# Causal attention stage: the triangle mask on the row-maximum scores moves from TensorE to VectorE, the output bias from TensorE to GpSimd

### What does this kernel compute?

```python
scores = jnp.einsum('bhqd,bhkd->bhqk', q, k) * scale
causal = jnp.triu(jnp.ones((s, s), dtype=bool), k=1)
scores = jnp.where(causal[None, None], -jnp.inf, scores)
attn = jax.nn.softmax(scores, axis=-1)
out = jnp.einsum('bhqk,bhkd->bhqd', attn, v)
out = out.transpose(0, 2, 1, 3).reshape(b, s, E)
return out @ wo + bo
# caller:
h = h + _L1_attn_ref(_layernorm(h, axis=-1), ...)
h = h + _L1_ffn_ref(_layernorm(h, axis=-1), ...)
```

### Which lines change?

In the causal stage, the matmul that added the triangle to the diagonal block of each score tile goes away. Each tile's scores are written right-aligned in their bank, so that the three diagonal blocks stand in the same columns; when all three tiles of a head are there, VectorE adds the triangle (`after`, made by GpSimd at the stage's start) to all three blocks in one instruction, waits for it, and then takes the three row maxima. The mask of the second, transposed scores stays on TensorE. The matmul of one row that added the output bias to each tile of the output projection goes away; GpSimd adds the bias to `h` in the projections' stage, after the layer norm has read it.

```diff
+    if causal:
+        after_set = sm("_after_set")
+        after = sb("_after", [TP, TP])
...
+            if causal:
+                nc.gpsimd.memset(after[:, :], 0.0).then_inc(after_set, 1)
+                pool.wait_ge(after_set, 1)
+                nc.gpsimd.affine_select(after[:, :], after[:, :], [[-1, TP]], ALU.is_ge, -1e30, base=0,
+                                        channel_multiplier=1).then_inc(after_set, 1)
...
                     w = TP * (j + 1) if causal else S
-                    mm = nc.tensor.matmul(p_s[:, j, 0:w], qst[...], kst[...],
-                                          start=True, stop=not causal, skip_group_check=causal)
-                    if causal:
-                        mm = nc.tensor.matmul(p_s[:, j, TP * j:w], t.identb[0:TP, 0:TP], t.above[:, 0, :],
-                                              start=False, stop=True, skip_group_check=True)
-                    mm.then_inc(s_made, 1)
+                    nc.tensor.matmul(p_s[:, j, 512 - w:512], qst[...], kst[...],
+                                     start=True, stop=True).then_inc(s_made, 1)
...
+                if causal:
+                    dve.wait_ge(s_made, NT * (NH * n + h + 1))
+                    diagonal = p_s[:, :, 512 - TP:512]
+                    nc.vector.tensor_tensor(diagonal, diagonal, after[:, :].unsqueeze(1).to_broadcast([TP, NT, TP]), ALU.add).then_inc(s_masked, 1)
+                    dve.wait_ge(s_masked, NH * n + h + 1)
                 for j in range(NT):
                     w = TP * (j + 1) if causal else S
-                    dve.wait_ge(s_made, NT * (NH * n + h) + j + 1)
-                    nc.vector.tensor_reduce(nmax[:, j, h:h + 1], p_s[:, j, 0:w], AX_X, ALU.max, negate=True).then_inc(s_max, 1)
+                    if not causal:
+                        dve.wait_ge(s_made, NT * (NH * n + h) + j + 1)
+                    nc.vector.tensor_reduce(nmax[:, j, h:h + 1], p_s[:, j, 512 - w:512], AX_X, ALU.max, negate=True).then_inc(s_max, 1)
...
             for j in (0,) if k == self.OUT else (1, 2):
-                nc.tensor.matmul(self.p_three[:, j, :], self.one_row[:, :], t.bo[0:1, :], start=True, stop=False)
                 for c in range(2):
-                    mm = nc.tensor.matmul(..., start=False, stop=(c == 1))
+                    mm = nc.tensor.matmul(..., start=(c == 0), stop=(c == 1))
...
                 for w in range(2):
                     cut[w].second(pool, n)
+                pool.wait_ge(xf.xn_ready, n + 1)
+                settle(pool, t)
+                h = t.h[:, ds(NT * n, NT), :]
+                nc.gpsimd.tensor_tensor(h, h, t.bo[:, :].unsqueeze(1).to_broadcast([TP, NT, D]), ALU.add).then_inc(biased, 1)
+                pool.wait_ge(biased, n + 1)
```

More of the change, by code:

```diff
@@ L693, in attention_beside @@
     stack_loaded, ones_set = sm("_stack_loaded"), sm("_ones_set")
-    s_made, s_max = sm("_s_made"), sm("_s_max")
+    s_made, s_masked, s_max = sm("_s_made"), sm("_s_masked"), sm("_s_max")
     max_cut, max_stored, max_loaded = sm("_max_cut"), sm("_max_stored"), sm("_max_loaded")
@@ L837, in scores @@
                     w = TP * (j + 1) if causal else S
-                    mm = nc.tensor.matmul(p_s[:, j, 0:w], qst[0:KROWS, ds(n % ring, 1), h, TP * j:TP * j + TP].rearrange("p a n -> p (a n)"),
-                                          kst[0:KROWS, ds(n % ring, 1), h, 0:w].rearrange("p a n -> p (a n)"),
-                                          start=True, stop=not causal, skip_group_check=causal)
-                    if causal:
-                        mm = nc.tensor.matmul(p_s[:, j, TP * j:w], t.identb[0:TP, 0:TP], t.above[:, 0, :],
-                                              start=False, stop=True, skip_group_check=True)
-                    mm.then_inc(s_made, 1)
+                    nc.tensor.matmul(p_s[:, j, 512 - w:512], qst[0:KROWS, ds(n % ring, 1), h, TP * j:TP * j + TP].rearrange("p a n -> p (a n)"),
+                                     kst[0:KROWS, ds(n % ring, 1), h, 0:w].rearrange("p a n -> p (a n)"),
+                                     start=True, stop=True).then_inc(s_made, 1)
             def shifted_scores(n, h, tiles):
@@ L1019, in _ @@
             dve.wait_ge(ones_set, 4)
+            if causal:
+                dve.wait_ge(after_set, 2)
             batch(0, *stages(0))
@@ L1378, in begin @@
         self.before32, self.before = tile("before32", [TP, TP]), tile("before", [TP, TP], BF16)
-        self.ones, self.one_row = tile("ones", [TP, 128], BF16), tile("one_row", [1, TP])
+        self.ones = tile("ones", [TP, 128], BF16)
         self.stats, self.mv = tile("stats", [TP, NT, 6]), tile("mv", [TP, NT, 2])
@@ L1426, in pool_begin @@
         nc.gpsimd.iota(self.first_u[:, :], [[CAP1, E1]], base=0, channel_multiplier=1).then_inc(self.filled, 1)
-        fills = ((self.ones, 1.0), (self.one_row, 1.0), (self.taken_before, 0.0), (self.chosen, 3e38), (self.plain, 1.0))
+        fills = ((self.ones, 1.0), (self.taken_before, 0.0), (self.chosen, 3e38), (self.plain, 1.0))
         for n, (tile, value) in enumerate(fills):
@@ L1494, in tensor @@
             for j in (0,) if k == self.OUT else (1, 2):
-                nc.tensor.matmul(self.p_three[:, j, :], self.one_row[:, :], t.bo[0:1, :], start=True, stop=False)
                 for c in range(2):
-                    mm = nc.tensor.matmul(self.p_three[:, j, :], self.xT[:, c, TP * j:TP * j + TP], t.wo[:, c, :], start=False, stop=(c == 1))
+                    mm = nc.tensor.matmul(self.p_three[:, j, :], self.xT[:, c, TP * j:TP * j + TP], t.wo[:, c, :], start=(c == 0), stop=(c == 1))
             if k == self.SUM:
@@ L1569, in vector_begin @@
         dve.wait_ge(self.loaded, 16 * len(self.loads))
-        dve.wait_ge(self.filled, 7)
+        dve.wait_ge(self.filled, 6)
         nc.vector.tensor_copy(self.before[:, :], self.before32[:, :]).then_inc(self.prepared, 1)
@@ L1911, in rotary_qkv @@
     rope_ready, high_ready, v_made, v_ready = sm("rope_ready"), sm("high_ready"), sm("v_made"), sm("v_ready")
+    biased = sm("biased")
     w_c = sb("w_c", [128, 2, 128])
```

### Where does the old version spend its time?

The page is one execution under the profiler, slowest core; times in us unless marked ns, Lnnn a source line. Parts: engine busy times, 40 slices in busy tenths (PEclk is TensorE's granted clock), DMA queues, the critical chain, the costliest instruction groups (busy, mean ns, idle before and its releaser), DMA issues. The chain is left out here.

```text
span 2211.1 us, 38279 instructions
## 1 busy us (share of the span) xinstructions
PE 1780.3 (81%) x10643; PEld 1271.9 (58%) x10644; DVE 895.1 (40%) x2738; ACT 597.4 (27%) x1426; POOL 580.3 (26%) x512
## 2 busy tenths in 40 slices
PE   8916659999998538996675689999999829999997
PEld 6713324555554318886343466666666529888886
DVE  5604446767774212332574454545552301111111
ACT  1102205444444102221231233333333102111111
POOL 2312210444445543544112001111011221111111
PEclk9855558889998768998786589999998769999999
DMA  4333473444440009998456342233110065555654
GB/s 112 126 117 80 102 89 40 66 47 47 47 47 9 9 9 251 270 268 195 106 102 120 44 58 52 46 57 55 26 34 20 22 255 164 157 171 165 174 163 106
DMA packets 206568, 222.71 MB, mean 101 GB/s; under 512 B 58487, under 2 KB 180745, under 8 KB 197924
## 3 DMA queue, kind: packets, MB, share of 16 engines
q1 hardware_dynamic: 156052, 198.27, 37.2%
q0 software_dynamic: 50448, 23.61, 7.3%
HBM read 159.61 MB, written 78.57 MB: 108 GB/s over the span
## 5 line engine op out<-in xcount | busy, mean ns | idle before, releaser
L932 ACT ACTIVATE a_probs<-a_pt 111x333 f32<-111x333 f32 (+2 forms) x768 | 280.4, 401 | 449.5 <-PE a_pt L859 237.5
L970 DVE TENSOR_REDUCE a_nmax<-a_ps 111x1 f32<-111x333 f32 (+2 forms) x768 | 299.5, 440 | 231.2 <-PE a_ps L842 132.3
L855 PE MATMUL a_pt<-a_qst,a_kst 99*111 (+3 forms) x768 | 224.2, 336 | 51.6 <-DMA a_qst<-rowmax 29.6
L1117 POOL DMA_INDIRECT disp<-a_r_row_now,a_r_slots x144 | 195.6, 1359 | 231.1 <-ACT a_r_row_now L1236 151.8
L838 PE MATMUL a_ps<-a_kst,a_qst 96*111 (+3 forms) x768 | 211.4, 353 | 55.2 <-DMA a_kst<-split 53.1
L855 PEld LDWEIGHTS a_pt<-a_qst,a_kst 99*111 (+1 forms) x768 | 108.9, 145 | 205.1 <-issue 132.5
L2161 PE MATMUL e_ph<-e_xT,e_w 128*128 128x128 f32 x1568 | 188.5, 280 | 23.6 <-DMA e_w2s<-in_ew 17.5
L2161 PEld LDWEIGHTS e_ph<-e_xT,e_w 128*128 128x128 f32 x1568 | 184.7, 195 | 31.9 <-issue 27.0
L2171 PE MATMUL e_py<-e_w2s,e_g 128*128 x784 | 180.1, 383 | 12.8 <-ACT e_g L2208 11.4
L838 PEld LDWEIGHTS a_ps<-a_kst,a_qst 96*111 (+1 forms) x768 | 113.6, 150 | 106.8 <-issue 23.2
L2171 PEld LDWEIGHTS e_py<-e_w2s,e_g 128*128 128x128 f32 x784 | 145.4, 190 | 37.0 <-issue 19.3
(11 more groups left out here) (292 smaller groups left out, 2566.6 us busy)
## 6 DMA issues: line engine op xcount, KB each, us to landing
e_w<-in_ew SPq DMA_DIRECT2D x49, 1024.0 KB, 5.8
e_w<-in_w SPq DMA_DIRECT2D x64, 352.0 KB
a_qst<-split SPq DMA_DIRECT2D x192, 83.2 KB, 3.5
a_kst<-split SPq DMA_DIRECT2D x192, 83.2 KB, 4.5
e_w<-in_w SPq DMA_DIRECT2D x64, 176.0 KB
disp<-empty SPq DMA_DIRECT2D x8, 1284.0 KB, 8.3
e_x<-disp SPq DMA_DIRECT2D x64, 160.5 KB, 4.3
e_w2s<-in_ew SPq DMA_DIRECT2D x8, 1024.0 KB, 14.6
```

The lines of the kernel that those rows point to most:

```text
L855: mm = nc.tensor.matmul(p_t[:, bank, q0:S], kst[:, ds(n % ring, 1), h, TP * i:TP * i + TP].rearrange("p a n -> p (a n)"), qst[:, ds(n % ri ...
L932: nc.scalar.activation(probs[h % (2 * NGROUP)][:, i, q0:S], p_t[:, (NT * h + i) % n_banks, q0:S], ACT.Exp).then_inc(exp_made, 1)
L970: nc.vector.tensor_reduce(nmax[:, j, h:h + 1], p_s[:, j, 0:w], AX_X, ALU.max, negate=True).then_inc(s_max, 1)
L1117: self.nc.gpsimd.indirect_dma_start(t.disp0, bass.IndirectOffsetOnAxis(ap=self.slots[:, j, k:k + 1], axis=0), self.row_now[:, j, :], None, ...
```

### How long did it take before?

| | before |
|---|---|
| median of 3 runs | 2213.6 us (2206.53 to 2216.94) |
| profiled execution's own time | 2212.96 us |
| span of the profile | 2211.1 us |
| TensorE (PE) busy | 1780.3 us, 81% |
| weight loads (PEld) busy | 1271.9 us, 58% |
| VectorE (DVE) busy | 895.1 us, 40% |
| ScalarE (ACT) busy | 597.4 us, 27% |
| GpSimd (POOL) busy | 580.3 us, 26% |
| granted TensorE clock, mean | 0.841 |

### What happened to the run time?

New time over old: 0.9958, so close to no change.

The changed kernel takes 2204.2 us (median of 20 runs, 2196.38 to 2220.93); the kernel before, over 20 runs, 2215.86 us. The ratio is 0.9958, 95% interval 0.9944 to 0.9972: 0.4% faster, some 9 us, where 27 us were forecast. Ratios compare the fast runs of two kernels, so they can differ a little from the ratio of the medians. The profiled execution has a span of 2199.0 us at a mean granted clock of 0.830 (before 2211.1 us at 0.841).

A forecast was written before the change was run, and what follows sets the result against it. TensorE was taken to set the pace in the steady causal stage, busy 47.2 of 50 us. Terms: -40 (masks 30, bias 10) + 10 waits + 2 first batch + 1 GpSimd = -27 us, so 2186 us, range 2166 to 2210.

The forecast's parts named there:

- The direction: Whole kernel: forecast to become faster, by 27 us; chance 0.80 for faster, 0.07 for slower.
- A change within 0.5%: Whole kernel: the case that its time stays within 0.5% of the kernel before; chance 0.13.
- the mask half: Causal stage: removing 384 mask matmuls gives about 30 us; waits take back 10, the first batch about 2.
- the bias half: Output projection: removing the bias matmuls gives 10 us; GpSimd's eight additions in the projections' stage cost 1 us.
- Three mask matmuls give back 0.27 us a head, 30 us: Causal stage, TensorE: 3 x 0.09 us a head, counted for 112 of 128 heads, about 30 us gained.
- VectorE's delay returns as 10 us of waits: Causal stage: VectorE's other work comes some 0.6 us later; part returns as TensorE waits, taken as 10 us.
- The delay of 0.6 us in every head: Strongest contrary case: full delay before TensorE's next wait in 112 heads costs 67 us, about 2240 us; slower 0.07.
- the stage's first batch: VectorE and TensorE alternate: a head grows from 1.2 to about 2.3 us, 17 us; store slack hides all but about 2.
- The addition: VectorE, causal stage: one 111 x 333 addition a head, priced at 0.50 us, fits in VectorE's idle half.
- GpSimd's addition of the bias: Projections' stage: eight additions of 111 x 768 fall mostly into GpSimd's idle time; cost 1 us.
- The bias matmuls give back 10 us: Steady causal stage, TensorE: 24 bias matmuls hold at most 16 us; with their overlap, 10 us gained.
- the ceiling read from the matmuls' busy time: Bias matmuls on TensorE: 12 fill 8.2 us of a stretch, so 24 hold at most 16 us.

### Why the prediction had the sign and missed the size

The direction was right and 2204.2 us lies in the range, the size was not: 27 us were forecast and 9 measured, a third. A change within 0.5%, which is what came, had been given a chance of 0.13. The direction was luck in part: the mask half had been forecast to give 18 us (30 less 10 and 2 of waits) and it cost 9 to 15, and the bias half, forecast at 9, gave 19.

**The main cause.** The change is two changes. Moving the bias to GpSimd alone made the kernel 19 us faster (ratio 0.9915). Moving the mask to VectorE alone made it slower (ratio 1.0068, 15 us; the medians differ by 2 us only), and on top of the moved bias it took the ratio from 0.9915 to 0.9958, 9 us. The mask half earned nothing for two reasons: the matmuls that it removes were almost free, and VectorE's addition makes TensorE wait and spend more time at its lower clock. The mean granted clock of the whole execution has a median of 0.832 over the 20 runs of the changed kernel, 0.841 and 0.843 over the 44 of the kernel before and 0.8425 over the 10 with the bias alone moved.

**"Three mask matmuls give back 0.27 us a head, 30 us": this step failed.** It took the 0.09 us from the start of a mask matmul to the start of the next one for its price. In the stage's loop (five of the eight samples) the score matmuls take their addresses from registers, and weight loads of successive score tiles start 0.22 us apart with a mask matmul between them or without. The stretch of a head's scores, from the first of them to the next other matmul, went from 0.68 to 0.62 us, not to 0.41. With the loop of TensorE written out the same stretch is 0.45 us with masks and 0.29 without, so three mask matmuls would be worth 0.16 us a head there. Leaving the mask matmuls out with nothing in their place made the kernel 13 us faster (6 to 20), not 30.

**"VectorE's delay returns as 10 us of waits": too small.** With the bias moved in both, a kernel with VectorE's addition and the mask matmuls stands at 0.9989 and one with the mask matmuls alone at 0.9915, so the addition costs about 16 us. Part of it is a longer handover. While the second sample's scores are made beside the first one's shifted scores, TensorE has little other work, and the ring of scores, addition, three reduces and the next scores, each waiting for the one before, sets the pace: 2.15 us a head in this timeline of VectorE in the changed kernel (idle time and what ended it in brackets):

```profile
1253.58 0.51 DVE L974 TENSOR_TENSOR a_ps<-a_ps,a_after 111x333 f32<-111x333 f32 x1 [0.62 <-PE a_ps L846]
1254.12 0.98 DVE L980 TENSOR_REDUCE a_nmax<-a_ps 111x1 f32<-111x111 f32 x3
1255.72 0.51 DVE L974 TENSOR_TENSOR a_ps<-a_ps,a_after 111x333 f32<-111x333 f32 x1 [0.62 <-PE a_ps L846]
```

These sixteen heads took 35.6 us with the whole change and 31.9 with the bias alone, and 29.8 with the masks left out and nothing added. In the steady part, two heads of a sample show it (a head is counted here from its first shifted score matmul to that of the next head): the ninth and tenth last 3.37 and 4.08 us at the full clock in the changed kernel, 2.99 and 3.48 before and 3.00 and 3.48 with the masks left out and nothing added. These two heads of one sample, changed kernel, then kernel before (columns: stretch, length, busy us of PE, PEld, DVE, ACT, POOL, then TensorE's granted clock, DMA share, GB/s):

```profile
1429.85:1437.30 7.45, 4.99 (x40) 2.70 (x41) 6.83 (x26) 1.92 (x6) 1.12 (x2) 1.00 0.01 1
```

```profile
1431.38:1437.83 6.45, 4.81 (x47) 2.91 (x47) 5.82 (x24) 1.91 (x6) 1.12 (x2) 1.00 0.01 1
```

VectorE enters them late, behind the layer norm and the cutting of the maxima into parts for the store, and TensorE waits:

```profile
1434.13 0.51 DVE L974 TENSOR_TENSOR a_ps<-a_ps,a_after 111x333 f32<-111x333 f32 x1
...
1434.68 0.98 DVE L980 TENSOR_REDUCE a_nmax<-a_ps 111x1 f32<-111x111 f32 x3
...
1435.10 0.59 PE L846 MATMUL a_ps<-a_kst,a_qst 96*111 x2 [0.55 <-DVE a_nmax L980]
```

The delay of 0.6 us in every head, which would have made the kernel slower by the prediction's own account, did not come: it stands in two heads of sixteen. But these 1.0 us a sample cancel what the removal gives at the full clock. Fourteen heads of a steady sample reach the full clock in each of three kernels; their medians sum to 53.4 us before, 51.1 with the bias alone and 51.3 with the whole change.

**The clock: no term of the forecast.** TensorE is granted one of two clock levels, 1.2 or 2.4 GHz (0.5 and 1.0 in the rows). In the five steady samples of the kernel before, the clock is low for 0 to 10 us each, from the ninth head on; in the changed kernel for 14 to 21 us. One sample, the stretch up to the end of its tenth head and the stretch behind it, changed kernel, then kernel before:

```profile
1425.00:1437.00 12.00, 9.27 (x66) 5.61 (x63) 9.71 (x31) 3.79 (x13) 1.12 (x2) 1.00 0.01 1
1437.00:1452.00 15.00, 14.31 (x66) 10.37 (x68) 6.93 (x29) 4.11 (x12) 0.50 (x1) 0.54 0.60 70
```

```profile
1427.00:1438.00 11.00, 9.25 (x73) 5.83 (x72) 7.58 (x26) 2.87 (x9) 1.12 (x2) 1.00 0.01 1
1438.00:1452.00 14.00, 13.11 (x86) 9.28 (x85) 6.44 (x29) 5.39 (x15) 0.50 (x1) 0.88 0.59 75
```

The price of the lower clock can be read from one head, the eleventh: it takes 6.94 us when it falls wholly into the lower clock and 4.59 us at the full one (two samples of the kernel with the mask half alone), 0.34 us for each microsecond at the lower level:

```profile
1437.55:1444.49 6.94, 6.87 (x35) 5.12 (x34) 1.89 (x6) 1.57 (x4) 0.50 (x1) 0.50 0.36 74
1505.23:1509.82 4.59, 4.01 (x35) 2.98 (x34) 2.33 (x8) 1.57 (x4) 0.50 (x1) 1.00 0.09 19
```

Over all heads it is less. At the full clock the sixteen heads of a steady sample sum to 60.5 us in the changed kernel and in the one with the bias alone; the eleventh and twelfth never reach it there and are taken from the kernel with the mask half alone and from the kernel before. The five samples of the changed kernel lie 21.2 us above that sum with 78.5 us at the lower level, those with the bias alone 8.3 us with 30.7: 0.27 us for each. The difference, 12.9 us, is all of what the five samples differ by (323.8 against 310.9). So the mask half loses there by the clock alone, as it is even at the full clock. The Trainium skill, "TensorE: Matmul & The Clock Gate", section "Terms", puts the penalty at the throttled time times the share of clock taken away, which would be 0.5 here. The trace does not agree; it gives 0.34 in the one head and 0.27 over the samples.

What lowers the clock is narrowed down, not settled. In the profiles it stays high (27, 31 and 21 us at the lower level in the five samples) in the three kernels that have the mask matmuls and not the addition, with or without the bias matmuls, looped or written out. It falls (65 to 79 us) in all five that leave out the matmuls, add VectorE's work, or both. Each of these readings is from one profile of its kernel, but every run recorded the mean clock of its whole execution. Its median is 0.832 to 0.835 in the four kernels with VectorE's addition (50 runs) and 0.841 to 0.844 in the three that stayed high (60 runs), so that the addition lowers the clock does not hang on one profile. With the masks left out and nothing added it is 0.8385 (12 runs), between the two; that the removal alone lowers the clock rests mainly on its one profile. The fall comes during or behind the ninth and tenth head, where TensorE is less busy (4.99 of 7.45 us in the changed kernel and 4.81 of 6.45 us before, in the lines above). Which moment decides it was not isolated.

**What held.** In the stage's first batch VectorE and TensorE alternate; a head went from 1.22 to 2.15 us, forecast 2.3, and nearly all of it disappeared in the wait for the store of the maxima: VectorE's idle time before it cuts the second half's maxima fell from 12.2 to 1.75 us, and the next batch began 39.0 us after the stage's first matmul instead of 38.4:

```profile
1247.11 0.18 DVE L989 CAST a_mparts<-a_nmax 111x24 bf16<-111x24 f32 x1 [1.75 <-DMA rowmax<-a_mturned]
```

The addition took 511 ns, forecast 500. GpSimd's addition of the bias (1.8 us each) left about a microsecond at the stage's start, as forecast: the fill that opens it began 10.1 us after GpSimd's last cast, not 9.2.

**"The bias matmuls give back 10 us": too small.** The bias half alone measured 19 us, where even the ceiling read from the matmuls' busy time was 16. In the five steady samples two heads shrank at the full clock, 4.10 to 3.36 and 5.23 to 3.69 us, 2.3 us together or 11.5 for the five, which is what these samples gained with the bias alone (322.4 to 310.9 us). Another large part lies behind them: the stretch from there to the experts' first matmul took 123.9 to 124.2 us in the three looped kernels with the bias moved and 131.5 to 134.6 us in the three without (128.8 and 127.6 us, before and after, with the loop written out). In the last sample, whose projection TensorE does alone and partly at the lower clock, the projection took 10.4 us before and 5.8 us after.

### What carries over to other kernels?

Price a matmul by what stands around it: if the next one waits for its address or issue, a cheap matmul in between costs almost nothing, and removing it gives almost nothing; look at the distance between starts of its neighbours, not only at the distance to the next. When an operation moves to another engine, look for the heads or tiles in which that engine comes late, since a balance over the whole stage hides them. Read the granted clock of the same stretch before and after: a shortened program can lose its gain to a lower clock, and only trying the two halves of a change apart shows which one pays. Where every run records its mean clock, use it: a profile is one execution.

### What was not expected of the hardware?

- A matmul whose operands are addressed through registers followed its like by 0.22 us; with fixed addresses, and a mask matmul still in between, by 0.11 and 0.15 us. Writing out TensorE's loop made the kernel before 1.2% faster (ratio 0.9882).
- The clock falls without any long wait. In the steady part of the changed kernel TensorE never waits longer than 1.1 us (list of waits: what waited, for what, total us, times, longest):

```profile
PE a_pt L859 <- ACT a_probs L936: 6.9, 26, 0.5
PE a_po L879 <- DVE a_att L1009: 5.6, 5, 1.1
```

  The Trainium skill, "TensorE: Matmul & The Clock Gate", section "A second HAM failure mode: psum-queue depth-cycling", describes a kernel in which frequent short idles between groups of matmuls make the clock go back and forth. The trace agrees in that the waits here are short and the clock falls in every sample; no run here shows that they are the same thing.
